# Mixture-of-experts stages: gathered rows turned by DMA transposes of fp16 parts instead of by TensorE and two splits

## The chip, the core and the metric

The kernel runs on one NeuronCore of a Trainium2 chip. The metric is the device time of one execution in microseconds (us). Before the change the median of three runs is 1289.78 us: the three are 1289.85, 1284.33 and 1289.78 us. Engines are called as in the profile: PE (TensorE matmuls), PEld (its weight loads), DVE (VectorE), ACT (ScalarE), POOL (GpSimd), SP (SyncE, which here only issues DMAs). A trailing q (SPq) means an engine's instruction queue.

## The reference

A block of four residual layers runs on 4 sequences of 1024 tokens of 128 features, in fp32: a single-head attention, an expert layer, an 8-head attention with rotary positions, and the same expert layer again. The change touches the expert layer alone:

```
k = int(2.0 * t / 8)                      # 256 tokens for each expert
probs = softmax(x_norm @ gate_w)          # (n, t, 8), then (n, 8, t)
g, m = top_k(probs, k)                    # each expert picks its own tokens
xin = x_norm[m]                           # gather rows
h = gelu(xin @ w1[e]) ; h = h @ w2[e]     # 128 -> 512 -> 128
out = zeros(n * t, d).at[m].add(g * h)    # scatter back, then bfloat16
x = x + out
```

With 4 sequences and 8 experts there are 32 pairs (sequence, expert). Below each pair is called a unit; each works on 256 rows.

## The kernel before

Precision comes from splitting: each fp32 operand of a matmul is held as an fp16 high part and an fp16 low part (the remainder), and a product is three fp16 matmuls (high*high, high*low, low*high) summed in PSUM.

The four layers are stages one after the other, each with its own `Block` of per-engine programs, and a barrier between. In front of each stage `raise_sems` lets SP add 8 to every semaphore of the stage, one instruction each, and clear those used again.

`ffn_route` (about 151 to 234 us in the profiled execution, and again at about 1025 to 1109) normalises x into `xs` (row of 128 features, and 8 further columns for the gate values, `ROW` = 136), makes the logits on PE, the softmax, and then lets DVE search each expert's threshold by many small rounds (`probe`: `tries`, three counting passes over `key`, a matmul, `found`). From the slots come the row numbers `idx`; the last DVE instruction of it starts at 233.81 us. Beside the search POOL writes the gate values into the rows of `xs` (L692), and SP stores `xs` to `xn` in HBM, four DMAs (L628).

`ffn_experts` runs the 32 units as a software pipeline. Each engine's order is written out by hand:

- POOL gathers the 256 rows of unit n by two indirect DMAs (L906) into `xg`, six buffers (`XB`), as soon as `y_lo` of unit n-6 is done.
- PE, for each unit n: `down(n)` (24 matmuls to `psY`, L937), `up(n + 2)` (12 matmuls of 256 columns to `psH`, L926), `turn(n + 3)` (two fp32 transposes of the gathered rows to `psX`, L917), `back(n)` (32 matmuls to `psA`, L954, that put the rows back at their places in the sequence by a 0/1 matrix `place`). `back(n)` waits for `y_lo` and `place` of unit n.
- ACT: `weigh(n)` (two activations `psY` to `y_hi`, scaled by the gate value, L988), `gelu(n + 2)` (`psH` to `hid`, L981), `cast(n + 3)` (`psX` to `xg_hi`, L976).
- DVE: `weigh_low(n)` (`y_lo`, two instructions, L1028), `places(n + 1)` (`place`, two, L1021), `split_high(n + 2)` (`hid_hi`, L1011), `low(n + 3)` (`xg_lo`, L1006), `split_low(n + 2)` (`hid_lo`, L1015). At the last unit of a sequence `close` copies `psA` to `rounded` (L1047), and at the third unit of the next one `finish` adds it to x (L1038), in the first expert stage followed by 8 statistics instructions (L172).
- SP only stores the output, in the second expert stage.

## Time and profile before

| | before |
|---|---|
| median of 3 runs | 1289.78 us (1284.33 to 1289.85) |
| the profiled execution's own time | 1284.61 us |
| its span in the trace | 1282.8 us |
| mean granted clock of PE over the span | 0.884 of full speed |
| PE busy | 954.0 us, 74% |
| DVE busy | 984.6 us, 77% |
| ACT busy | 674.2 us, 53% |
| POOL busy | 754.2 us, 59% |
| DMA queues' share of the 16 engines | 48.8% (hardware queue), 3.0% (gathers) |

The time of an execution is the span plus what lies around it, 1284.61 - 1282.8 = 1.8 us here. The busy shares are means over stages with different limits: the rotary attention (about 411 to 1025 us) has most of the work, and the change doesn't touch it. The clock column of a stretch reads 1.00 where PE is granted 2.4 GHz and 0.50 where it is granted 1.2 GHz. An idle time "<- X" means that the engine waited and X was what came last.

### The profile page before, as it was taken

What the parts mean: (1) busy time and instruction counts of PE and PEld (TensorE: products, weight loads), DVE (VectorE), ACT (ScalarE), POOL (GpSimd) and SP (SyncE); (2) the same over time, 40 slices, a digit from 0 to 9 for tenths busy, and PEclk for the clock granted to TensorE, in tenths of its full rate; (3) what the DMA queues carried; (4) which work ended last, traced back from release to release, by engine and by line L of the source; (5) the groups of instructions that cost most, each with busy time, mean ns of one, the idle gap of its engine ahead of it and who ended that gap; (6) DMA issues with size and microseconds to landing.
All of it is one profiled execution on the core that took longest, in us unless ns stands there. A gap on an engine that the chain in (4) does not pass through costs nothing. (4 is left out here: it accounts for less than half of the span.)

```text
span 1282.8 us, 28258 instructions
## 1 busy us (share of the span) xinstructions
PE 954.0 (74%) x10886; PEld 744.1 (58%) x10886; DVE 984.6 (77%) x2194; ACT 674.2 (53%) x1281; POOL 754.2 (59%) x406
## 2 busy tenths in 40 slices
PE   3555221499996579999899999998999630299997
PEld 1221120398896236666666667666767530199996
DVE  5598778578886448888988888888888668578876
ACT  2786220143341357777777878777877440044342
POOL 0364200444430499999999999999999000254450
PEclk9898555599999579999999999999999855599999
DMA  8000020111110139999999999999999720011111
GB/s 310 1 0 1 1 70 0 28 31 32 28 28 2 49 69 180 178 176 175 170 181 181 174 163 175 177 173 173 176 175 169 125 71 0 18 34 47 33 49 34
DMA packets 319524, 123.72 MB, mean 96 GB/s; under 512 B 292640, under 2 KB 310048, under 8 KB 319136
## 3 DMA queue, kind: packets, MB, share of 16 engines
q1 hardware_dynamic: 315296, 112.99, 48.8%
q0 software_dynamic: 4096, 8.92, 3.0%
q8 instruction: 88, 1.44, 0.5%
q14 instruction: 44, 0.36, 0.1%
HBM read 18.84 MB, written 6.55 MB: 20 GB/s over the span
## 5 line engine op out<-in xcount | busy, mean ns | idle before, releaser
L906 POOL DMA_INDIRECT xg<-xn,idx x128 | 142.8, 1116 | 260.4 <-DVE y_lo L1028 115.0
L1254 PE MATMUL psO<-v_hi,pT_hi 128*128 128x128 f16 x1152 | 202.5, 220 | 17.5 <-DMA pT_lo<-p_lo 14.6
L1262 DVE TENSOR_REDUCE nmax<-psS 128x1 f32<-128x1024 f32 (+7 forms) x256 | 182.3, 748 | 27.4 <-PE psS L1205 27.4
L1254 PE MATMUL psO<-v_hi,pT_lo 128*128 128x128 f16 x1152 | 202.4, 220 | 0.0
L1254 PE MATMUL psO<-v_lo,pT_hi 128*128 128x128 f16 x1152 | 202.3, 220 | 0.0
L1307 ACT ACTIVATE psS<-psS,nmax 128x1024 f32<-128x1024 f32 (+7 forms) x256 | 184.2, 723 | 12.7 <-DVE nmax L1262 12.6
L1270 DVE TENSOR_TENSOR p_lo<-psS,p_hi 128x1024 f16<-128x1024 f32 x144 | 173.3, 1203 | 0.1
L1315 ACT ACTIVATE p_hi<-psS 128x1024 f16<-128x1024 f32 x144 | 147.2, 1022 | 4.9 <-DMA pT_lo<-p_lo 4.3
L1203 PE MATMUL psS<-qk_hi,qk_hi 128*128 128x512 f16 (+3 forms) x384 | 126.0, 328 | 31.1 <-POOL qk_lo L1481 20.2
L1472 POOL TENSOR_TENSOR turned<-straight,cos 128x1024 f32<-128x1024 f32 x48 | 113.0, 2354 | 54.9 <-ACT straight L1324 54.9
L1254 PEld LDWEIGHTS psO<-v_hi,pT_hi 128*128 128x128 f16 x1152 | 113.3, 98 | 33.2 <-DMA pT_lo<-p_lo 22.6
L954 PE MATMUL psA<-y_hi,place 128*128 128x128 f16 x1024 | 121.8, 220 | 13.8 <-DVE y_lo L1028 12.9
L1203 PE MATMUL psS<-qk_lo,qk_hi 128*128 128x512 f16 (+3 forms) x384 | 125.9, 328 | 0.0
L1203 PE MATMUL psS<-qk_hi,qk_lo 128*128 128x512 f16 (+3 forms) x384 | 124.2, 328 | 0.0
L954 PE MATMUL psA<-y_lo,place 128*128 128x128 f16 x1024 | 121.2, 219 | 0.0
L1254 PEld LDWEIGHTS psO<-v_lo,pT_hi 128*128 128x128 f16 x1152 | 113.4, 98 | 8.9
L1478 POOL TENSOR_TENSOR qk_hi<-turned,swapped 128x1024 f16<-128x1024 f32 x48 | 115.6, 2408 | 3.8
L1285 DVE SCALAR_TENSOR_TENSOR y<-psO,rinv,y 128x128 f32<-128x128 f32 x224 | 70.5, 346 | 60.2 <-issue 58.1
L988 ACT ACTIVATE y_hi<-psY,xg 128x128 f16<-128x128 f32 x128 | 40.0, 363 | 144.2 <-PE psY L937 144.2
L1474 POOL TENSOR_TENSOR swapped<-swapped,sin 128x1024 f32<-128x1024 f32 x48 | 113.2, 2358 | 1.8 <-DMA swapped<-straight 1.8
L1254 PEld LDWEIGHTS psO<-v_hi,pT_lo 128*128 128x128 f16 x1152 | 113.4, 98 | 0.0
L1479 POOL TENSOR_TENSOR turned<-turned,swapped 128x1024 f32<-128x1024 f32 x48 | 112.8, 2351 | 0.0
(230 smaller groups left out, 2885.9 us busy)
## 6 DMA issues: line engine op xcount, KB each, us to landing
swapped<-straight SPq DMA_DIRECT2D x96, 256.0 KB, 4.3
xn<-xs SPq DMA_DIRECT2D x8, 544.0 KB, 5.6
w_raw<-in_w SPq DMA_DIRECT2D x2, 2048.0 KB, 10.5
pT_lo<-p_lo SPq DMA_TRANSPOSE x144, 3.5
x<-in_x SPq DMA_DIRECT2D x4, 512.0 KB, 5.2
xg<-xn,idx POOLq DMA_INDIRECT x128, 2.7
pT_hi<-p_hi SPq DMA_TRANSPOSE x128, 3.7
out<-x SPq DMA_DIRECT2D x4, 512.0 KB, 3.2
```

The source lines that it names most:

```text
L906: pool.indirect_dma_start(xg[n % XB][:, c, :], None, xn_dram, bass.IndirectOffsetOnAxis(ap=idx[:, c, n:n + 1], axis=0)).then_inc(s_xg[n % ...
L954: last = pe.matmul(psA[h][:, t * P:(t + 1) * P], place[n % 2][:, c, at:at + P], r[n % 2][:, c, :], start=(u == 0 and t == 0 and c == 0 and ...
L1203: pe.matmul(bank[:, base + c:base + end], l[r][1 + g][:, rows], rr[r][0][:, c:end], start=(i == 0), stop=(i == 2 and end < width))
L1254: last = pe.matmul(psO[:, z * P:(z + 1) * P], p[:, at + i, :], v[r][:, i, cols], start=(i == 0 and m == 0), stop=(i == q and m == 2))
L1262: last = nc.vector.reduce_max(nmax[:, u, z:z + 1], bank_of(u)[:, columns(at, q)], AX_X, negate=True)
L1270: nc.vector.tensor_tensor(p_lo[r][:], bank_of(u)[:], p_hi[r][:], ALU.subtract).then_inc(s_lo, 1)
L1307: last = nc.scalar.activation(tile, tile, ACT.Exp, bias=nmax[:, u, z:z + 1], scale=1.0, accum_out=rowsum[:, u, z:z + 1])
L1315: nc.scalar.activation(p_hi[r][:], bank_of(u)[:], ACT.Copy).then_inc(s_hi, 1)
L1472: nc.gpsimd.tensor_tensor(from_cos[:], straight[p % 2][:], w["cos"][:], ALU.mult).then_inc(s_pool, 1)
L1474: nc.gpsimd.tensor_tensor(from_sin[:], from_sin[:], w["sin"][:], ALU.mult).then_inc(s_pool, 1)
L1478: nc.gpsimd.tensor_tensor(hi[:], from_cos[:], from_sin[:], ALU.add).then_inc(s_pool, 1)
L1479: nc.gpsimd.tensor_tensor(from_cos[:], from_cos[:], from_sin[:], ALU.add).then_inc(s_pool, 1)
```

## The change

In `ffn_route` the stored row no longer is the 128 fp32 features. `rows` (again 136 words of 4 bytes) takes 128 fp16 high parts, 128 fp16 low parts and the 8 fp32 gate values. `xs` becomes a plain tile of 128 features for each row. ACT makes the high parts by four copies behind its `Exp`, POOL the low parts by four subtractions, one behind each of its four gate instructions, and SP stores the four sequences one by one when their low parts are there.

In `ffn_experts` PE's `turn`, ACT's `cast` and DVE's `low` go, with `psX`, `xg_hi` and `xg_lo`. Instead SP issues two DMA transposes for each unit, from a buffer of `xg` seen as fp16 to one of four buffers `xgT`. They wait for the gather, and for `up` of unit n-4 that read the buffer before. `up(n)` waits for the transposes and reads the two parts from `xgT`. The output stores move between the transposes in SP's program. Two semaphores more are raised ahead of `ffn_route`, one more ahead of `ffn_experts`.

The diff, cut to its core (left out: new semaphore names, and `xs[:, i, 0:P]` written as `xs[:, i, :]`):

```diff
@@ -577,7 +577,8 @@
-        xs = sb("xs", [P, NT, ROW])
+        xs, rows = sb("xs", [P, NT, P]), sb("rows", [P, NT, ROW])
+        parts = rows[:].bitcast(F16)
@@ -622,10 +624,10 @@
         with nc.Block() as block:
             @block.sync
             def _(sp):
-                need(sp, s_gates, B)
                 for b in range(B):
-                    xs_done(sp, b)
-                    sp.dma_start(xn_tiles[:, b * T:(b + 1) * T, :], xs[:, b * T:(b + 1) * T, :]).then_inc(s_xn, 16)
+                    need(sp, s_low, b + 1)
+                    need(sp, s_gates, b + 1)
+                    sp.dma_start(xn_tiles[:, b * T:(b + 1) * T, :], rows[:, b * T:(b + 1) * T, :]).then_inc(s_xn, 16)
                 need(sp, s_xn, 16 * B)
 
             @block.tensor
@@ -689,8 +691,12 @@
 
                 need(pool, s_pairs, 1)
                 for b in range(B):
-                    nc.gpsimd.tensor_scalar(xs[:, b * T:(b + 1) * T, P:ROW].rearrange("p (q h) e -> p q h e", h=HALVES),
+                    tiles = slice(b * T, (b + 1) * T)
+                    nc.gpsimd.tensor_scalar(rows[:, tiles, P:ROW].rearrange("p (q h) e -> p q h e", h=HALVES),
                                             by_tile(pairs[:], b), 1.0 / WS, None, op0=ALU.mult).then_inc(s_gates, 1)
+                    need(pool, s_high, b + 1)
+                    nc.gpsimd.tensor_tensor(parts[:, tiles, P:2 * P], xs[:, tiles, :], parts[:, tiles, 0:P],
+                                            ALU.subtract).then_inc(s_low, 1)
 
             @block.scalar
             def _(act):
@@ -717,6 +723,9 @@
+                for b in range(B):
+                    xs_done(act, b)
+                    nc.scalar.activation(parts[:, b * T:(b + 1) * T, 0:P], xs[:, b * T:(b + 1) * T, :], ACT.Copy).then_inc(s_high, 1)
@@ -864,25 +873,24 @@
-    XB = 6
+    XB, TB = 6, 4
...
         xg = [sb(f"xg{i}", [P, CH, ROW]) for i in range(XB)]
-        xg_hi, xg_lo = ([sb(f"xg_{n}{i}", [P, CAP], F16) for i in range(2)] for n in ("hi", "lo"))
+        xgT = [sb(f"xgT{i}", [P, CH, 2, P], F16) for i in range(TB)]
-        psX = ps("psX", [P, 512])
         s_xg = [sem(f"gathered{i}", swdge=True) for i in range(XB)]
-        s_xT, s_xhi, s_xlo, s_h, s_gelu = sem("xg_T"), sem("xg_hi"), sem("xg_lo"), sem("h"), sem("gelu")
+        s_turned, s_h, s_gelu = [sem(f"turned{i}") for i in range(TB)], sem("h"), sem("gelu")
@@ -910,20 +918,13 @@
-                def turn(n):
-                    pe.wait_ge(s_xg[n % XB], 16 * CH * (n // XB + 1))
-                    need(pe, s_xlo, n)
-                    for c in range(CH):
-                        last = pe.transpose(psX[:, c * P:(c + 1) * P], xg[n % XB][:, c, 0:P], w["ident"][:])
-                    last.then_inc(s_xT, 1)
-
                 def up(n):
-                    need(pe, s_xlo, n + 1)
+                    need(pe, s_turned[n % TB], 16 * CH * (n // TB + 1))
                     need(pe, s_gelu, n - 1)
                     for f in range(FC):
                         col = (n % E * FC + f) * P
-                        for i, (l, r) in enumerate(((net.hi, xg_hi), (net.hi, xg_lo), (net.lo, xg_hi))):
-                            last = pe.matmul(psH[n % 2][:, f * CAP:(f + 1) * CAP], l["w1"][:, col:col + P], r[n % 2][:],
+                        for i, (l, part) in enumerate(((net.hi, 0), (net.hi, 1), (net.lo, 0))):
+                            last = pe.matmul(psH[n % 2][:, f * CAP:(f + 1) * CAP], l["w1"][:, col:col + P], xgT[n % TB][:, :, part, :],
@@ -956,25 +957,16 @@
-                turn(0)
                 for n in range(LOOK):
                     up(n)
-                    turn(n + 1)
                 for n in range(UNITS):
                     down(n)
                     if n + LOOK < UNITS:
                         up(n + LOOK)
-                    if n + LOOK + 1 < UNITS:
-                        turn(n + LOOK + 1)
                     back(n)
 
             @block.scalar
             def _(act):
-                def cast(n):
-                    need(act, s_xT, n + 1)
-                    need(act, s_h, n - 1)
-                    nc.scalar.activation(xg_hi[n % 2][:], psX[:, 0:CAP], ACT.Copy).then_inc(s_xhi, 1)
-
@@ -1046,10 +1030,8 @@
-                low(0)
                 for n in range(LOOK):
                     split_high(n)
-                    low(n + 1)
@@ -1071,12 +1050,24 @@
+                def turn(n):
+                    sp.wait_ge(s_xg[n % XB], 16 * CH * (n // XB + 1))
+                    need(sp, s_h, n - TB + 1)
+                    for c in range(CH):
+                        sp.dma_start_transpose(xgT[n % TB][:, c, :, :], xg[n % XB][:].bitcast(F16)[:, c, 0:2 * P]).then_inc(s_turned[n % TB], 16)
+
+                def store(b):
+                    need(sp, s_added, 2 * b + 2)
+                    sp.dma_start(out.rearrange("(t p) c -> p t c", p=P)[:, b * T:(b + 1) * T, :],
+                                 net.x[:, b * T:(b + 1) * T, :]).then_inc(s_out, 16)
+
+                for n in range(UNITS):
+                    turn(n)
+                    if out is not None and n >= E and n % E == E - 1:
+                        store(n // E - 1)
                 if out is not None:
-                    out_tiles = out.rearrange("(t p) c -> p t c", p=P)
-                    for b in range(B):
-                        sp.wait_ge(s_added, ONE + 2 * b + 2)
-                        sp.dma_start(out_tiles[:, b * T:(b + 1) * T, :], net.x[:, b * T:(b + 1) * T, :]).then_inc(s_out, 16)
-                    sp.wait_ge(s_out, ONE + 16 * B)
+                    store(B - 1)
+                    need(sp, s_out, 16 * B)
```

On PE, in the middle of the pipeline, between the last matmuls of an `up` (`psH`) and the first of a `back` (`psA`), stood before (semaphores in brackets):

```order
492 L926 MATMUL psH_214<-xg_hi_195,w_hi 128x256
493 L926 MATMUL psH_214<-xg_lo_197,w_hi 128x256
494 L926 MATMUL psH_214<-xg_hi_195,w_lo 128x256
495 L917 MATMUL psX<-ident,xg_192 128x128 [waits xg_lo_226,gathered4_222]
496 L917 MATMUL psX<-ident,xg_192 128x128
497 L954 MATMUL psA_216<-y_hi_205,place_209 128x128 [waits place_234,y_lo_233]
498 L954 MATMUL psA_216<-y_lo_207,place_209 128x128
```

The same place of the changed kernel, one `down` to the next `back`:

```order
1121 L927 MATMUL psH_216<-xgT_198,w_hi 128x256 x2
1122 L927 MATMUL psH_216<-xgT_198,w_lo 128x256
1123 L927 MATMUL psH_216<-xgT_198,w_hi 128x256 x2
1124 L927 MATMUL psH_216<-xgT_198,w_lo 128x256
1125 L955 MATMUL psA_218<-y_hi_208,place_212 128x128 [waits place_237,y_lo_236]
1126 L955 MATMUL psA_218<-y_lo_210,place_212 128x128
```

The two `psX` rows between `up` and `back` are gone; `back` follows `up` and has the same two waits as before.

On DVE, one unit of the pipeline before, from `y_lo` to `y_lo` of the next unit:

```order
334 L1028 SCALAR_TENSOR_TENSOR y_lo_207<-psY,xg_189,y_hi_205 128x128 [waits y_hi_232]
335 L1028 SCALAR_TENSOR_TENSOR y_lo_207<-psY,xg_189,y_hi_205 128x128
336 L1021 TENSOR_SCALAR place_208<-iota,token 128x1024 [waits rows_back_235]
337 L1021 TENSOR_SCALAR place_208<-iota,token 128x1024
338 L1011 CAST hid_hi_201<-hid_199 128x1024 [waits y_231,gelu_228]
339 L1006 TENSOR_TENSOR xg_lo_196<-psX,xg_hi_194 128x256 [waits xg_hi_225]
340 L1015 TENSOR_TENSOR hid_lo_203<-hid_199,hid_hi_201 128x1024 [waits hid_hi_229]
341 L1028 SCALAR_TENSOR_TENSOR y_lo_206<-psY,xg_190,y_hi_204 128x128 [waits y_hi_232]
```

And one unit of the changed kernel:

```order
336 L1012 SCALAR_TENSOR_TENSOR y_lo_209<-psY,xg_193,y_hi_207 128x128 [waits y_hi_235]
337 L1012 SCALAR_TENSOR_TENSOR y_lo_209<-psY,xg_193,y_hi_207 128x128
338 L1005 TENSOR_SCALAR place_212<-iota,token 128x1024 [waits rows_back_238]
339 L1005 TENSOR_SCALAR place_212<-iota,token 128x1024
340 L995 CAST hid_hi_203<-hid_201 128x1024 [waits y_234,gelu_231]
341 L999 TENSOR_TENSOR hid_lo_205<-hid_201,hid_hi_203 128x1024 [waits hid_hi_232]
342 L1012 SCALAR_TENSOR_TENSOR y_lo_210<-psY,xg_194,y_hi_208 128x128 [waits y_hi_235]
```

`xg_lo` stood between `hid_hi` and `hid_lo`, which needs `hid_hi`; now the two follow each other directly.

On SP the expert stage had no instruction that moves data in its first run. Now its program begins with these (`gathered` are the gathers' semaphores, `h` counts finished `up`s):

```order
39 L1057 DMA_TRANSPOSE xgT_197<-xg_191 128x2x128 [waits gathered0_220]
40 L1057 DMA_TRANSPOSE xgT_197<-xg_191 128x2x128
41 L1057 DMA_TRANSPOSE xgT_198<-xg_192 128x2x128 [waits gathered1_221]
42 L1057 DMA_TRANSPOSE xgT_198<-xg_192 128x2x128
43 L1057 DMA_TRANSPOSE xgT_199<-xg_193 128x2x128 [waits gathered2_222]
44 L1057 DMA_TRANSPOSE xgT_199<-xg_193 128x2x128
45 L1057 DMA_TRANSPOSE xgT_200<-xg_194 128x2x128 [waits gathered3_223]
46 L1057 DMA_TRANSPOSE xgT_200<-xg_194 128x2x128
47 L1057 DMA_TRANSPOSE xgT_197<-xg_195 128x2x128 [waits h_230,gathered4_224]
```

The fifth unit is the first whose transposes wait for a buffer.

## Rows read from the trace of the kernel before

**Rows 1.** Busy times by stretch: start:end, length, then busy of each engine.

```profile
319.04:323.70 4.66, 4.66 (x74) 4.47 (x71) 3.55 (x8) 1.92 (x4) 2.04 (x3) 1.00 0.13 32
1262.99:1267.65 4.66, 4.61 (x71) 4.21 (x69) 3.52 (x8) 1.65 (x3) 0.00 (x0) 1.00 0.02 4
1267.65:1272.32 4.67, 3.31 (x60) 3.14 (x58) 2.60 (x5) 0.62 (x2) 0.00 (x0) 1.00 0.00 0
```

**Rows 2.** Timeline (start, length, instruction, idle before): a unit, then a later `back`.

```profile
320.58 0.62 ACT L988 ACTIVATE y_hi<-psY,xg 128x128 f16<-128x128 f32 x2 [2.06 <-PE psY L937]
321.23 0.61 DVE L1028 SCALAR_TENSOR_TENSOR y_lo<-psY,xg,y_hi 128x128 f16<-128x128 f32 x2 [0.80 <-ACT y_hi L988]
321.69 0.38 PE L917 MATMUL psX<-ident,xg 128*128 128x128 f32 x2
321.90 0.23 PE L954 MATMUL psA<-y_hi,place 128*128 128x128 f16 x1
...
401.10 0.23 PE L954 MATMUL psA<-y_hi,place 128*128 128x128 f16 x1 [1.36 <-DVE y_lo L1028]
```

**Rows 3.** Timeline of DVE: the two splits of `hid`, with `xg_lo` between and without.

```profile
392.82 0.69 DVE L1011 CAST hid_hi<-hid 128x1024 f16<-128x1024 f32 x1 [0.31 <-ACT hid L981]
393.76 1.22 DVE L1015 TENSOR_TENSOR hid_lo<-hid,hid_hi 128x1024 f16<-128x1024 f32 x1
...
397.48 0.69 DVE L1011 CAST hid_hi<-hid 128x1024 f16<-128x1024 f32 x1 [0.31 <-ACT hid L981]
398.21 1.23 DVE L1015 TENSOR_TENSOR hid_lo<-hid,hid_hi 128x1024 f16<-128x1024 f32 x1
```

**Rows 4.** Chain that ended last, second expert stage: `down` of units 9, 10, 12.

```profile
1168.32 1.34 PE psY L937 x24
...
1172.98 1.34 PE psY L937 x24
...
1182.62 1.34 PE psY L937 x24
```

**Rows 5.** Timeline, `back` of unit 27 in the first expert stage.

```profile
387.11 0.23 PE L954 MATMUL psA<-y_hi,place 128*128 128x128 f16 x1 [1.82 <-DVE y_lo L1028]
```

**Rows 6.** Chain that ended last, start of the second expert stage.

```profile
1114.84 0.70 PE psX L917 x2
...
1116.47 2.75 PE psH L926 x12
...
1121.38 2.76 PE psH L926 x12
...
1128.74 1.96 PE psA L954 x32
```

**Rows 7.** Busy times by stretch, start of the first expert stage (third number from the right: PE's clock).

```profile
247.00:251.00 4.00, 4.00 (x25) 3.25 (x26) 1.24 (x2) 1.26 (x2) 3.39 (x3) 0.50 0.21 52
251.00:257.00 6.00, 5.26 (x78) 4.84 (x77) 6.00 (x12) 1.96 (x5) 4.72 (x4) 0.99 0.16 37
```

**Rows 8.** DMA transposes of the rotary attention, 460 to 480 us, and the gathers' landing.

```profile
L1453 SPq DMA_TRANSPOSE pT_lo<-p_lo x3: 1291/1323/1358, 469.5 to 479.1; - x3
DMA to landing us min/median/max: 3.1/3.2/5.1
...
DMA to landing us min/median/max: 2.4/2.7/3.9
```

**Rows 9.** Timeline of DVE and POOL in the first attention: one copy twice, POOL's subtraction.

```profile
43.76 1.90 DVE L338 COPY vsum_b<-vsum 128x128 f32<-128x128 f32 x1
...
72.52 0.23 DVE L338 COPY vsum_b<-vsum 128x128 f32<-128x128 f32 x1
...
43.45 2.12 POOL L517 TENSOR_TENSOR w_lo<-w_raw,w_hi 128x1024 f16<-128x1024 f32 x1 [3.31 <-ACT w_raw L472]
```

**Rows 10.** Timeline of the first routing: POOL's gate values, and the search's first `tries`.

```profile
173.47 1.71 POOL L692 TENSOR_SCALAR xs<-pairs 128x64 f32<-128x64 f32 x4 [38.01 <-DVEq L768]
...
174.62 0.23 DVE L781 TENSOR_SCALAR tries<-steps,base 128x4 f32<-128x4 f32 x1
```

More of the change, by code:

```diff
@@ L602, in ffn_route @@
         s_xn, s_sub, s_exp, s_pairs, s_gates = sem("xn_dram"), sem("sub"), sem("exp"), sem("pairs"), sem("gates_in_rows")
+        s_high, s_low = sem("rows_high"), sem("rows_low")
         s_key, s_cnt, s_count = sem("key"), sem("cnt"), sem("count")
@@ L636, in turn @@
                     for t in range(T):
-                        last = pe.transpose(psT[b % 2][:, t * P:(t + 1) * P], xs[:, b * T + t, 0:P], w["ident"][:])
+                        last = pe.transpose(psT[b % 2][:, t * P:(t + 1) * P], xs[:, b * T + t, :], w["ident"][:])
                     last.then_inc(s_xT, 1)
@@ L703, in norm_x @@
                         i = b * T + t
-                        nc.scalar.activation(xs[:, i, 0:P], net.x[:, i, :], ACT.Identity, bias=shift[:, i:i + 1],
+                        nc.scalar.activation(xs[:, i, :], net.x[:, i, :], ACT.Identity, bias=shift[:, i:i + 1],
                                              scale=rstd[:, i:i + 1]).then_inc(s_xs[b % 2], 1)
@@ L733, in norm_x @@
                         i = b * T + t
-                        nc.vector.tensor_scalar(xs[:, i, 0:P], net.x[:, i, :], mean[:, i:i + 1], rstd[:, i:i + 1],
+                        nc.vector.tensor_scalar(xs[:, i, :], net.x[:, i, :], mean[:, i:i + 1], rstd[:, i:i + 1],
                                                 op0=ALU.subtract, op1=ALU.mult).then_inc(s_xs[b % 2], 1)
@@ L989, in weigh @@
                                              scale=weight(n, c)).then_inc(s_yhi, 1)
-                cast(0)
                 for n in range(LOOK):
                     gelu(n)
-                    cast(n + 1)
                 for n in range(UNITS):
@@ L998, in _ @@
                         gelu(n + LOOK)
-                    if n + LOOK + 1 < UNITS:
-                        cast(n + LOOK + 1)
             @block.vector
             def _(dve):
-                def low(n):
-                    need(dve, s_xhi, n + 1)
-                    nc.vector.tensor_tensor(xg_lo[n % 2][:], psX[:, 0:CAP], xg_hi[n % 2][:], ALU.subtract).then_inc(s_xlo, 1)
                 def split_high(n):
@@ L1061, in _ @@
                         split_high(n + LOOK)
-                    if n + LOOK + 1 < UNITS:
-                        low(n + LOOK + 1)
-                    if n + LOOK < UNITS:
                         split_low(n + LOOK)
```

## The prediction, made before the changed kernel ran

> **What bounds the kernel now.** I read the table of busy shares first, but a mean over four stages can't decide this: the change sits in the two expert stages (247 to 407 us and 1118 to 1278 us) and in the routing before each. So the next view was the busy times of one unit. In the middle of a stage PE is busy for all of 4.66 us of a 4.66 us unit, at clock 1.00, and DVE for only 3.55 [rows 1]. That looks like a stage bound by PE, in which every PE instruction removed is time won. The last three units contradict it. No `turn` is left for them, since there is nothing more to gather. The first of them still takes 4.66 us with `turn` gone, and the next takes 4.67 us with `turn` and `up` both gone and PE busy for only 3.31 us [rows 1]. So a second loop has the same length as PE's work, and it doesn't contain `turn`.
>
> The timeline shows it [rows 2]. `y_hi` starts at 320.58 when the last `psY` has come, `y_lo` at 321.23, and it ends at 321.84 (321.23 + 0.61). `back` starts at 321.90, 0.06 later. That is also the moment at which the transposes begun at 321.69 let it start. In a late unit without them `back` at 401.10 is 1.36 us of idle time after PE's last work, and what it waited for is `y_lo`. The loop is: `down` 1.34 us, then about 1.5 us until `y_lo` has passed through ACT and DVE, then `back` 1.79 us: 4.66 us. I compared the ends of `y_lo` and the starts of `back` in all 64 units: the distance is 0.05 to 0.07 us in each one.
>
> **The change part by part.**
>
> 1. PE's two transposes. They take 0.21 us of PE's time in a unit (321.69 to 321.90 [rows 2]). With them gone PE is through with `up` at 321.69, but `back` still waits for `y_lo` until 321.90. In the steady units the gain is 0.00 to 0.01 us each: 0. What is late next is the same `y_lo`.
>
> 2. ACT's `cast`. It runs behind `gelu`, and ACT is busy for 1.92 us of 4.66 [rows 1] and idle for 2.06 before `y_hi` [rows 2]. Gain: 0.
>
> 3. DVE's `xg_lo`. The distance from the start of `hid_hi` to that of `hid_lo` is 0.94 us with it (392.82 to 393.76) and 0.73 without (397.48 to 398.21) [rows 3], as `hid_lo` then meets the latency of `hid_hi` instead. So DVE wins 0.21 us in a unit. In steady units that goes into its idle 0.80 us before `y_lo` [rows 2]. It counts only where DVE is late. That is so in the units behind `close` and behind `finish`. There the distance from one `down` to the next rises from 4.66 to 4.98: two units from 1172.98 to 1182.62 are 9.64 = 4.66 + 4.98, where the unit before took 4.66 [rows 4]. In the first stage `finish` has the statistics too, and PE idles 1.82 us [rows 5]. These are 6 units in each stage, 12 in all. In each DVE has been running without a pause since `hid_hi`, so each gives back the 0.21: 12 x 0.21 = 2.5 us.
>
> 4. The start of a stage. Before: the gather has landed at 1114.8, then `psX` 1114.84, `up(0)` 1116.47, `up(1)` 1121.38 (held up by `xg_lo` of unit 1 behind `gelu` and `hid_hi` of unit 0), first `back` 1128.74 [rows 6]: 13.9 us. Now: landing, L for both transposes, then `up(0)` and `up(1)` without a gap, about 2.55 and 2.76 us, then from the end of `up(1)` (1121.38 + 2.76 = 1124.14) to `back` 4.60 us, less 0.21 for `xg_lo`. The sum is L + 9.7 us, and equal to before at L = 4.2 us. For L no row has this size. The nearest rows are transposes four times as large: 3.1 to 5.1 us from issue to landing, median 3.2, and 1.3 us of SP's time for each issue [rows 8]. The second of two then lands at 1.3 + 5.1 = 6.4 us at worst. The smallest landing of any transfer in my rows is 2.4, a gather [rows 8], taken as the lower end. I take 3.8: 3.2 plus half an issue. Gain 0.4 us in a stage (from a gain of 1.8 to a loss of 2.2), 0.8 for both.
>
> 5. The clock at the start. It reads 0.50 until 251 and 0.99 behind [rows 7], and before it rose PE had worked through from `up(1)` on, after an idle stretch behind `up(0)`. Now PE works through from `up(0)` on but idles up to 0.8 us before `down(0)`, as `hid_lo(0)` comes later than the end of `up(1)`. If the clock rises with `up(1)`, this saves 2.5 - 1.3 = 1.2 us in a stage. If it rises a unit later, `up(2)` and `back(0)` cost twice their 1.3 and 1.8, a loss of 3.1. I take 0 and keep both ends.
>
> 6. Steady transposes. Gathers of unit n are issued right behind `y_lo(n-6)`, `up(n)` runs just before `y_lo(n-2)`: four units, 18.6 us, less 1.5. Two gather issues, a landing of at most 3.9 and L up to 6.4 [rows 8] make 12 to 13. Cover left: 4 us. SP's issues are 2 x 1.3 = 2.6 us of 4.66, and the DMA engines are 0.13 busy [rows 1]. The output stores now in SP's queue wait for `finish`, and the transposes behind them are needed four units later. Cost: 0. If the cover were gone, each unit would be late by the excess.
>
> 7. The routing. ACT's four copies (1.0 us each) and POOL's four subtractions run from about 173.5 on. POOL's chain is 4 x (0.43 + 2.13) = 10.2 us [rows 9, 10], so the last low parts are there at about 184, the stores some 7 us later, and the gathers start at 236. All of this is hidden by 40 us. But it lies beside the search, which is serial on DVE, and here the trace speaks against the change. A copy of DVE that takes 0.23 us took 1.90 when it met such a subtraction of POOL (43.45 to 45.57), 1.67 us more [rows 9]. The search's `tries`, at 174.62 and then every 2.3 us [rows 10], is a small SBUF to SBUF instruction like that copy. At most each of the four subtractions holds one up: 4 x 1.67 = 6.7 us in a routing. At least none: 0. After the first wait the search falls in step with POOL's period of 2.56 us against its own 2.3, so I take one wait of 1.2 and some 0.3 behind it: 1.5 us, 3.0 for both routings.
>
> The Trainium skill, page "SBUF — State Buffer", section "Who interferes with whom", says that VectorE in a two-port mode and GpSimd share one port pair, that it is an exclusive lock, and that whoever comes second blocks for the whole instruction; a form with an accumulator and a reduction don't enter it. By that rule the counting passes are free and only `tries` and a few one-element instructions are held, one for each subtraction. The trace agrees with the lock on the copy above; that `tries` takes the pair no row shows.
>
> 8. Semaphores. Three more raises ahead of each pair of stages, each an instruction of SP on the path: under 0.05 us each as estimated from the 2.4 us in which all of a stage's some 40 are done. Cost 0.2.
>
> Sum: 0 - 2.5 - 0.8 + 0 + 3.0 + 0.2 = -0.1 us against the profiled execution's 1284.61 (span 1282.8 and 1.8 around it): 1284.5. That execution and one of the three runs lie near 1284.4, two runs near 1289.8, so the median is 0.4% above what the trace explains. Carried over to the median the sum is 1289.7; as the median of the changed kernel may fall on either of the levels 1284.5 and 1289.7, I say 1288.
>
> **Rivals.**
> (a) PE is the bound after all: 64 x 0.21 = 13.4 us more are won, 1288 - 13 = 1275. For it speaks PE's 4.66 of 4.66; against it the three units of [rows 1]. Chance 0.03.
> (b) The start wins and the search isn't touched: L = 2.4 and an early clock give 2 x (1.8 + 1.2) = 6.0, DVE's 2.5 more, routing 0: -8.3, so 1280. For it: `tries` has 3 elements in a row, which may keep it from taking what the copy took. Against it: L must be below anything seen for a transpose. With part of this, over 0.5% faster than before. Chance 0.18.
> (c) POOL's subtractions hold the search: 4 x 1.67 for each routing, 13.4, the start neutral, -2.5 and +0.2: +11, so 1299. It decides from the point where the eight subtractions cost more than 8.7 us together (6.4 beyond the 2.3 won elsewhere), 1.1 us each. For it: the copy's 1.67; against it: the search falls in step, and its counting passes are longer than its small instructions. Chance 0.12.
> (d) The change doesn't do what it says: `up` reading two parts of `xgT` with a step between is slower. Up to 0.2 us in a unit is then hidden by the time `turn` gave back. This needs no case of its own.
>
> **How the numbers follow.** What the measurement can tell from no change is about 0.5%, 6.4 us. The forecast, no change, has 0.67, with its own range from 1282 to 1292. Faster by over 0.5%: (a) and (b), 0.21. Slower by over 0.5%: 0.12, case (c). The range reaches from most of (b) to half of (c): 1279 to 1295.
>
> **What would show it.** In the changed trace: no `psX` rows; the unit still 4.66 us, with PE now idle 0.2 us before each `back`, waiting for `y_lo`; the units behind `close` and `finish` 4.77 instead of 4.98, and 0.2 us less idle in the first stage; transposes landing 2.4 to 5 us after issue, `up(1)` right behind `up(0)`; single `tries` up to 1.7 us long, or idle time before them, between 174 and 184 us, and POOL's low parts behind them at about 184. I am wrong if the steady unit is shorter than 4.6 us, if `up` in mid-stage waits for a transpose, or if the search is longer by more than 4 us.

## The result, and the profile after

The changed kernel takes 1289.40 us (median of 20 runs, 1286.49 to 1296.84), and the kernel before 1286.69 us in the 20 runs beside them (1281.51 to 1289.85). The ratio is 1.0027, with an interval from 1.0014 to 1.0040: slower by 3.5 us (1.8 to 5.2; the ratio compares runs taken side by side, and the two medians alone lie 2.7 us apart). This lies in the range forecast, but it is a slowdown that the measurement tells from nothing, where the forecast said no change and its sum -0.1 us.

The head of the page after (busy time, share, count):

```profile
span 1288.1 us, 27970 instructions
PE 944.5 (73%) x10758; PEld 728.3 (57%) x10758; DVE 975.6 (76%) x2130; ACT 663.9 (52%) x1225; POOL 762.0 (59%) x414
```

The engines lost what the diff takes from them: PE 9.5 us, DVE 9.0, ACT 10.3, while POOL gained 7.8. The span grew by 5.3. To find where, I cut both traces at the same instructions. A row is the sum of the two layers unless it says otherwise, in us:

| stretch | before | after | difference |
|---|---|---|---|
| first attention (not touched, ahead of the change) | 153.25 | 151.96 | -1.3 |
| routing up to the search | 42.75 | 42.76 | 0.0 |
| **the two searches** | 70.01 | 73.84 | **+3.83** |
| search to the first gather | 53.98 | 54.48 | +0.5 |
| first gather to the first `back` | 35.65 | 34.66 | -1.0 |
| rest of the expert stages | | | -2.4 |
| rotary attention (not touched) | 613.62 | 619.26 | +5.6 |

In the code that was changed the account is +0.95 us (515.93 to 516.88). The rest stands in code that wasn't. These are one trace of each kernel; the section on the mixed kernels shows how far such a table may be trusted, and its row "first gather to the first `back`" doesn't hold over several traces.

**The unit.** Stretches of one unit: mid-stage, then the first of the last three; these answer to [rows 1] (same columns).

```profile
318.96:323.62 4.66, 4.61 (x72) 4.22 (x69) 3.32 (x7) 1.65 (x3) 2.02 (x3) 1.00 0.26 56
1263.61:1268.27 4.66, 4.61 (x72) 4.22 (x69) 3.20 (x7) 1.65 (x3) 0.00 (x0) 1.00 0.10 28
```

The timeline of one unit after (PE, ACT and DVE, answering to [rows 2]):

```profile
320.50 0.62 ACT L980 ACTIVATE y_hi<-psY,xg 128x128 f16<-128x128 f32 x2 [2.33 <-PE psY L938]
...
321.15 0.61 DVE L1012 SCALAR_TENSOR_TENSOR y_lo<-psY,xg,y_hi 128x128 f16<-128x128 f32 x2 [1.00 <-ACT y_hi L980]
...
321.50 0.27 PE L927 MATMUL psH<-xgT,w_lo 128*128 128x256 f16 x1
321.82 0.23 PE L955 MATMUL psA<-y_hi,place 128*128 128x128 f16 x1
...
400.21 0.23 PE L955 MATMUL psA<-y_hi,place 128*128 128x128 f16 x1 [1.36 <-DVE y_lo L1012]
```

The transposes are gone and the unit is 4.66 us as before. `y_lo` ends at 321.76 and `back` starts 0.06 later. The last matmul of `up` starts 0.32 before `back`, and one of the twelve takes 0.11 of PE's time, so PE now stands still for 0.2 us. It gained the 0.21 us and spends it on the same wait.

**The units behind `close`** (chain that ended last; [rows 4] before):

```profile
1165.19 1.34 PE psY L938 x24
...
1174.62 1.35 PE psY L938 x24
```

Two units take 9.43 = 4.66 + 4.77, where they took 9.64.

**The start of the second stage** (chain; [rows 6] before):

```profile
1119.44 2.56 DMA xg<-xn,idx
1123.26 2.73 DMA xgT<-xg
1126.04 2.76 PE psH L927 x12
```

The gather lands at 1122.00 and `up(0)` starts at 1126.04: L is 4.0 us. All 128 transposes, from the source view of their line (issue time in ns min/median/max; last row in us):

```profile
L1057 SPq DMA_TRANSPOSE xgT<-xg x128: 1167/1246/2214, 241.1 to 1258.7; - x128
...
DMA to landing us min/median/max: 2.3/2.5/4.3
```

**The search.** Timeline of POOL and DVE at the start of the first search ([rows 9, 10] before, where these four `tries` take 0.23 each; from the fifth on they take 0.29 in both kernels):

```profile
172.64 2.13 POOL L698 TENSOR_TENSOR rows<-xs,rows 128x1024 f16<-128x1024 f32 x1
173.34 1.45 DVE L790 TENSOR_SCALAR tries<-steps,base 128x4 f32<-128x4 f32 x1
174.83 0.48 DVE L794 TENSOR_SCALAR_CACHE_REDUCE reached<-key,tries 128x256 f16<-128x256 f32 x1
...
175.30 2.12 POOL L698 TENSOR_TENSOR rows<-xs,rows 128x1024 f16<-128x1024 f32 x1
175.63 0.47 DVE L794 TENSOR_SCALAR_CACHE_REDUCE reached<-key,tries 128x256 f16<-128x256 f32 x1
177.00 0.16 DVE L800 TENSOR_REDUCE found<-found 128x1 f32<-128x5 f32 x1
177.19 0.25 DVE L790 TENSOR_SCALAR tries<-steps,found 128x3 f32<-128x3 f32 x1
177.95 2.12 POOL L698 TENSOR_TENSOR rows<-xs,rows 128x1024 f16<-128x1024 f32 x1
179.44 0.66 DVE L790 TENSOR_SCALAR tries<-steps,found 128x3 f32<-128x3 f32 x1
180.60 2.12 POOL L698 TENSOR_TENSOR rows<-xs,rows 128x1024 f16<-128x1024 f32 x1
182.09 0.15 DVE L806 COPY base<-found 128x1 f32<-128x1 f32 x1
182.28 0.47 DVE L790 TENSOR_SCALAR tries<-steps,found 128x3 f32<-128x3 f32 x1
```

The first `tries` ends at 174.79, as the subtraction under it does (174.77). The counting passes aren't held: the one right behind takes 0.48 and the one at 175.63, under the next subtraction, 0.47. Nor are the reduction at 177.00 (0.16) and the copy of one element at 182.09 (0.15), which take as long without a subtraction beside them. What each of the four takes beyond 0.23 is 1.22 + 0.02 + 0.43 + 0.24 = 1.91 us, the whole difference between the searches (36.92 and 35.00).

### The profile page after: what moved, and what is told of

Its sections match the earlier page's. It is cut to its first block and busy times, and to the rows that moved or that the text cites. A ratio compares the mean times of both kernels' runs of the same rounds, so it can differ in the third digit from the quotient of the medians.

```text
span 1288.1 us, 27970 instructions
## 1 busy us (share of the span) xinstructions
PE 944.5 (73%) x10758; PEld 728.3 (57%) x10758; DVE 975.6 (76%) x2130; ACT 663.9 (52%) x1225; POOL 762.0 (59%) x414
## 5 line engine op out<-in xcount | busy, mean ns | idle before, releaser
L914 POOL DMA_INDIRECT xg<-xn,idx x128 | 133.4, 1042 | 253.5 <-DVE y_lo L1012 121.4
L1245 PE MATMUL psO<-v_hi,pT_hi 128*128 128x128 f16 x1152 | 205.9, 222 | 18.5 <-DMA pT_lo<-p_lo 15.3
L1245 PE MATMUL psO<-v_lo,pT_hi 128*128 128x128 f16 x1152 | 205.8, 222 | 0.0
L1245 PE MATMUL psO<-v_hi,pT_lo 128*128 128x128 f16 x1152 | 205.8, 222 | 0.0
L1298 ACT ACTIVATE psS<-psS,nmax 128x1024 f32<-128x1024 f32 (+7 forms) x256 | 184.2, 723 | 14.5 <-DVE nmax L1253 14.4
L955 PEld LDWEIGHTS psA<-y_hi,place 128*128 128x128 f16 x1024 | 98.5, 98 | 33.2 <-DVE y_lo L1012 33.2
```

Source lines behind the costliest of these rows:

```text
L914: pool.indirect_dma_start(xg[n % XB][:, c, :], None, xn_dram, bass.IndirectOffsetOnAxis(ap=idx[:, c, n:n + 1], axis=0)).then_inc(s_xg[n % ...
L955: last = pe.matmul(psA[h][:, t * P:(t + 1) * P], place[n % 2][:, c, at:at + P], r[n % 2][:, c, :], start=(u == 0 and t == 0 and c == 0 and ...
L1245: last = pe.matmul(psO[:, z * P:(z + 1) * P], p[:, at + i, :], v[r][:, i, cols], start=(i == 0 and m == 0), stop=(i == q and m == 2))
L1298: last = nc.scalar.activation(tile, tile, ACT.Exp, bias=nmax[:, u, z:z + 1], scale=1.0, accum_out=rowsum[:, u, z:z + 1])
```

## The experiments

Two theories at first. **S**: the loss is the subtractions beside the search. **A**: most of it is the untouched attention, and taking S away doesn't bring it back.

### Without the subtractions

ACT writes stand-ins for the low parts (x scaled by 2^-12 instead of the remainder), and POOL is free of them.

```diff
-                    nc.gpsimd.tensor_tensor(parts[:, tiles, P:2 * P], xs[:, tiles, :], parts[:, tiles, 0:P], ALU.subtract).then_inc(s_low, 1)
+                    nc.scalar.activation(parts[:, b * T:(b + 1) * T, P:2 * P], xs[:, b * T:(b + 1) * T, :], ACT.Copy, scale=2.0 ** -12).then_inc(s_low, 1)
```

> The changed kernel, but the low parts are made by ACT as scaled copies of the rows (so they are not the remainders) and POOL's four subtractions are gone. Theory A (POOL's subtractions hold the search's tries): each search is back from 36.9 to 35.0 us between the first tries and the first 'above', no tries is longer than 0.3 us, and the time is 3.8 us below the changed kernel's: against the kernel before about 0.0 (ratio 1.0000, the changed kernel having 1.0027). Rival B (the loss sits in the rotary attention, 5.6 us longer in the profiled execution of the changed kernel, because something of the expert stages carries over): searches shorter too, but the time stays at least 2 us above before (ratio 1.002 or more) and the attention lasts about 619 us again.

Measured 1285.27 us, ratio 1.0000 (0.9980 to 1.0019). The searches take 34.99 and 35.00, and the first four `tries` 0.23 each, as before:

```profile
177.34 0.23 DVE L788 TENSOR_SCALAR tries<-steps,base 128x4 f32<-128x4 f32 x1
```

The 3.83 us are the subtractions', shown in the trace. The times agree with it (a ratio 0.0027 below the changed kernel's, 3.5 us, each ratio uncertain by 0.0013 to 0.002). The attention of this trace took 616.3 us, but its execution was 2.8 us above the median of this kernel's runs, so that length isn't the usual one.

### The subtractions in eight pieces each

```diff
-                    nc.gpsimd.tensor_tensor(parts[:, tiles, P:2 * P], xs[:, tiles, :], ...
+                    for i in range(b * T, (b + 1) * T):
+                        last = nc.gpsimd.tensor_tensor(parts[:, i, P:2 * P], xs[:, i, :], parts[:, i, 0:P], ALU.subtract)
```

> The changed kernel with each of POOL's four subtractions of 1024 elements cut into eight of 128. Theory A (a lock held for the whole instruction): tries then waits for at most one of about 0.3 us, so the search is 35.2 to 36.0 us instead of 36.92. Rival E (POOL's use of the port takes bandwidth for as long as it works, whatever the size): the search stays at 36.9 or grows, since POOL now works longer.

Ratio 1.0011 (0.9988 to 1.0035). The search is 35.62, so 0.62 above the one alone instead of 1.92, though POOL needs 3.14 us for eight pieces instead of 2.13. A piece is 0.4 us long, and no `tries` was held for more than 0.25 (this one for 0.21):

```profile
175.36 3.14 POOL L699 TENSOR_TENSOR rows<-xs,rows 128x128 f16<-128x128 f32 x8
...
180.98 0.44 DVE L791 TENSOR_SCALAR tries<-steps,found 128x3 f32<-128x3 f32 x1
```

So DVE waits for the end of the one POOL instruction that it meets, and the price follows its length. The trace shows that; the time (between those of the kernel before and the changed one) can't tell the two apart.

### The parts made early by POOL

POOL copies and subtracts as soon as a sequence is normalised, ahead of the search; ACT's four copies go.

> The changed kernel with both parts of the rows made by POOL ahead of the softmax (a copy and a subtraction for each sequence as soon as its normalised rows are there), none by ACT, so that POOL only writes gate values during the search. Theory A: each search 35.0 us; POOL's 4 x (1.2 to 2.1 + 2.1) us end at about 172 to 175, so the first tries may still be held once, and DVE's normalising of the third sequence (8 instructions of 0.34 us) may be held by 1 to 2 us, which the wait for ACT behind it hides in part. Time 2 to 4 us below the changed kernel: ratio to before 0.9995 to 1.001. Rival B: ratio 1.002 or more, attention about 619 us.

Ratio 1.0066 (1.0042 to 1.0089), where I had expected 0.9995 to 1.001: worse. The searches are clean (34.99), but the routing ahead of them grew from 21.4 to 25.4 us each. Timeline of DVE and POOL:

```profile
157.88 2.13 DVE L744 TENSOR_SCALAR xs<-x,mean,rstd 128x128 f32<-128x128 f32 x8
160.08 1.04 POOL L695 CAST rows<-xs 128x1024 f16<-128x1024 f32 x1 [22.12 <-DVE xs L744]
160.12 1.01 DVE L755 SCALAR_TENSOR_TENSOR gate_lo<-gate,gate_hi 128x8 f16<-128x8 f32 x1
161.06 6.61 DVE L744 TENSOR_SCALAR xs<-x,mean,rstd 128x128 f32<-128x128 f32 x8
161.19 2.19 POOL L697 TENSOR_TENSOR rows<-xs,rows 128x1024 f16<-128x1024 f32 x1
```

`gate_lo` ends at 161.13, where POOL's copy ends (161.12), and the eight normalising instructions behind it take 6.61 us beside POOL and 2.13 alone. With `gate_lo` that is 5.3 us more of DVE's time, of which 4.0 arrive at the search, since DVE had waited for ACT behind it; more than the 1.9 that each search had lost.

### `psY` in two banks, the parts late but ahead of the search

If `y_lo` bounds the unit, then letting its first half start when the first half of `down` is done must shorten the unit, up to PE's own work (4.66 - 0.21 = 4.45). The bank that `psX` left makes room for it.

```diff
-        psY = ps("psY", [P, 512])
+        psY = [ps(f"psY{i}", [P, 512]) for i in range(CH)]
...
-                    last.then_inc(s_y, 1)
+                        last.then_inc(s_y, 1)
...
-                    need(act, s_y, n + 1)
+                        need(act, s_y, CH * n + c + 1)
...
-                    need(dve, s_yhi, CH * (n + 1))
+                        need(dve, s_yhi, CH * n + c + 1)
```

> The changed kernel with psY in two PSUM banks (the second is the one that psX had), so that ACT and DVE start on the first half of y when its 12 matmuls are done. Theory A (the unit of 4.66 us is the loop down, y_hi, y_lo, back; the transposes' 0.21 us were hidden behind it): the loop's wait falls from 1.52 to about 0.9 us, below the 1.31 us of 'up', so PE becomes the bound with 4.45 us for a unit: 0.21 us in some 50 units, 10 us less than the changed kernel, ratio to before 0.995. Rival C (PE is slower for another reason, for example reading the two strided parts, and the unit stays): units stay at 4.66 us, ratio 1.0027.

> The edits of the two runs before together. Theory A: the gains add, 3 + 10 us below the changed kernel, ratio to before 0.9925 (0.991 to 0.995). Rival B or C: one of the two is missing from it.

> Like the run with both edits (parts made by POOL ahead of the softmax, psY in two banks), but POOL starts only when DVE's normalising of the third sequence is through, so that its instructions lie beside DVE's subtractions from PSUM. Theory A (a POOL instruction holds DVE's instructions that use two SBUF inputs or the two-port form, and those alone): the stretch from the routing's first DVE instruction to tries is 21.4 to 22 us, not 25.4; the search 35.0; against the changed kernel -3.8 for the searches and -8.1 for the two banks, ratio to before about 0.993 (0.991 to 0.996). Rival D (POOL holds any DVE instruction with an SBUF operand): the stretch stays at 24 to 26 us and the ratio at 0.999.

With two banks alone 1280.92, ratio 0.9963 (0.9944 to 0.9983); with the early parts too 0.9993 (0.9972 to 1.0014), where I had expected 0.9925, because the early parts cost 4 us in each routing instead of gaining. The third has POOL's copies and subtractions start only when DVE's normalising is over, so that they meet PSUM work that they don't hold (`xT_lo` 1.23 us as ever), and are done before the search: 1277.76, ratio **0.9947** (0.9926 to 0.9967). It beats both kernels: searches 35.03 and 35.04, routing ahead of them 21.4 and 21.2.

A unit with two banks, by its busy times:

```profile
320.50:324.94 4.44, 4.44 (x71) 4.30 (x69) 3.33 (x7) 1.76 (x3) 1.89 (x3) 1.00 0.23 50
```

4.44 us, PE without a pause: now it is bound by PE, and `back` starts 0.36 after `y_lo` has ended. This shows both what bound the unit (`y_lo`) and what the freed PE time is worth once that is gone. Two banks in the kernel before weren't run; that they would gain nothing there is argued from PE's 4.66 busy us of 4.66 [rows 1]. I had counted 10 us for both stages and got 3.3 and 4.9. Two reasons stand in the trace. The units behind `close` and `finish` are set by DVE's own work: 4.66 + 4.77 became 4.44 + 4.99, the same 9.43, which holds for 12 units of each stage. And in the first stage PE's clock fell once behind the wait at `finish`:

```profile
304.00:308.00 4.00, 2.15 (x27) 1.75 (x24) 3.97 (x13) 1.76 (x3) 0.00 (x0) 1.00 0.28 49
308.00:312.00 4.00, 3.79 (x46) 3.80 (x47) 2.77 (x5) 0.00 (x0) 2.89 (x2) 0.67 0.14 34
312.00:316.00 4.00, 4.00 (x56) 3.86 (x54) 1.96 (x5) 1.76 (x3) 1.50 (x2) 0.90 0.15 33
```

Two units took 12.74 us there instead of 11.11, 1.6 more.

### Is the rest in the attention?

Both kernels without the rotary attention (one call left out, so the output isn't the block's):

> The kernel before with the rotary attention left out (routing and experts run twice, one behind the other). It removes the 613 to 619 us whose length varies most from one execution to the next; the reference for the next run. Expected: about 1286.5 - 614 = 672 us.

> The changed kernel with the rotary attention left out. Theory A (the change costs what the stages' lengths show: searches +3.8, gathers' start +0.5, starts of the experts -1.0, units behind close and finish -2.4): 1 us (0 to 2) longer than the short kernel before. Rival B (the measured 3.5 us are in the stages that both short kernels keep, for example ahead of the profiled span or in the first attention): 3 to 4 us longer. If A holds here, what is left of the 3.5 us is in the rotary attention or is scatter.

670.92 and 671.17 us: +0.25 (five runs each, 670.14 to 671.44 and 670.09 to 672.19), uncertain by some 1.1 us as estimated from these ten times. Their traces have +0.9 in the stages of the change. That is less than the 3.5 (1.8 to 5.2) of the whole kernels, so it looked as if a part needed the attention to appear; how much, these numbers leave open.

What in the new expert stages could do that to it? PE's missing work, DMA transposes, a delay ahead of it:

```diff
+                    if n + LOOK + 1 < UNITS:
+                        for c in range(CH):
+                            pe.transpose(psX[:, c * P:(c + 1) * P], w["wo"][:, c * P:(c + 1) * P], w["ident"][:])
```

> The changed kernel with two fp32 transposes (of a constant tile, to the free PSUM bank, read by none) put back on PE at the place of 'turn', 0.21 us in each of the first 29 units of a stage. Theory A (the loop over y_lo hid them): the units stay at 4.66 us and the times within 0.2% of the changed kernel's, ratio to before 1.002 to 1.0035. Rival (PE bound after all, and the changed kernel lost 12 us elsewhere): units 4.87 us and 12 us more, ratio 1.012.

> The kernel before, to which SP's two DMA transposes for each unit are added (of a constant fp16 tile to a tile that none reads; SP waits for the gather and for xg_lo of the unit). All of the kernel before stays. Theory A (the loop, the search and the starts explain the change; transposes by themselves cost nothing): stages as before, noting nothing but scatter, ratio 1.000 (0.998 to 1.002). Rival B (the 2 to 2.5 us that the stages' lengths don't explain come from the transposes ahead of the rotary attention, which itself issues 272 of them from the same queue): ratio 1.0015 to 1.002 and the attention at 616 us or more instead of 613.6.

> The kernel before, unchanged, as a kernel under test: a second profile of it, and the scatter of the comparison itself. Theory A' (the rotary attention's length is scatter from execution to execution, 610.7 to 619.3 us in the seven profiles of changed kernels so far): ratio 1.000 and an attention anywhere from 611 to 619 us. Rival B: the attention within 1 us of 613.6 again, below most of the changed kernels'.

The first is the changed kernel with idle fp32 transposes on PE, the second the kernel before with idle DMA transposes, the third the kernel before again. Ratios 1.0017 (1.0002 to 1.0032), 1.0008 (0.9994 to 1.0023), 1.0004 (0.9987 to 1.0020); attentions 616.1, 611.9 and 612.2 us. The first answers a question about the unit as well: with 0.21 us of PE work put back into it the unit stays at 4.66 to 4.67 us, so that time was indeed hidden behind `y_lo`. On the attention one trace each says little, as will be seen: 616.1 lies among the changed kernel's lengths and 611.9 and 612.2 among the old one's. Then one, three and five `reduce_max` of DVE (some 1.1 us each) behind the first expert stage:

```diff
+                if out is None:
+                    for i in range(1):
+                        nc.vector.reduce_max(hid[0][:, i:i + 1], w["cos"][:], AX_X)
```

> The kernel before with one DVE reduction of 1024 elements (1.2 us, read by none) at the end of its first expert stage, so that the rotary attention starts 1.2 us later and nothing else changes. In three profiles of kernels with the old experts the attention took 613.6, 612.2 and 611.9 us, in eight of kernels with the new ones 610.7 to 619.3. Theory F (its length hangs on when it starts against the steps in which PE's clock is granted): the attention changes by more than the 0.2 us of a repeated profile in its later part, to anywhere from 611 to 619 us, so the time moves by -1 to +7 us for 1.2 us of delay. Rival G (something that the new experts leave behind lengthens it): the attention stays at 612 to 613.6 us, and the time grows by 1.2 us.

> The same with three reductions, 3.5 us. Theory F: an attention of some other length in 611 to 619 us; rival G: 612 to 613.6 us and 3.5 us more in time (ratio 1.0027).

> The same with five reductions, 5.8 us. Theory F: an attention of some other length in 611 to 619 us; rival G: 612 to 613.6 us and 5.8 us more in time (ratio 1.0045).

> The changed kernel with one such reduction at the same place, 1.2 us. Theory F: the attention leaves 619.3 us and comes out anywhere in 611 to 619, with the clock above 0.98 in its main part if it is short. Rival G: it stays above 615.

Ratios 1.0009 (0.9997 to 1.0021), 1.0034 (1.0019 to 1.0049), 1.0052 (1.0033 to 1.0072), and 1.0034 (1.0018 to 1.0049) for the changed kernel with one. The time rises by about the delay itself. The old kernel's attentions stay at 613.6, 613.8 and 613.0: no delay tried makes it as long as 619. The changed kernel's is 614.1 where it had been 619.3, so it didn't stay.

### Old and new layers mixed, and the changed kernel again

> The first expert layer (routing and experts) as before, the second as changed. Known parts, from the changed kernel's own stages: second search +1.9, gather +0.4, start -0.6, rest of the experts -1.2, so +0.5 us. Theory G (what the new first expert stage leaves behind lengthens the unchanged rotary attention): the attention is as in the kernel before, 612 to 614 us in the trace, and the time is before + 0.5 us (ratio 1.0004). Theory P (it hangs on the program as a whole, its length and where things lie, not on what ran ahead): the attention can come out anywhere from 611 to 619 us, in this kernel as in the next, and if it is long here, with old code ahead of it, G falls.

> The first expert layer as changed, the second as before. Known parts: first search +1.9, gather +0.1, start -0.4, rest -1.2, so +0.4 us. Theory G: the attention takes 615 to 619 us, and the time is before + 3.2 us (ratio 1.0025). Theory P: this program is as long as the one with the layers the other way round, so both have attentions that need not differ in G's sense; a long one there and a short one here would be against G outright.

> The changed kernel once more, beside the two mixed ones. Both theories: 1.0027 of the kernel before within its interval (1.0014 to 1.004); a second profile tells whether the attention's 619.3 us in the first profile is what this kernel always has (G and P: 615 to 619.5) or one draw of a spread (then 613 to 616 can come out too).

Ratios 1.0005 (0.9988 to 1.0023), 0.9998 (0.9979 to 1.0016) and 1.0024 (1.0006 to 1.0042). Three things follow. The searches add up: 36.90 only where the layer is new, 35.00 where it is old. The kernel with the old layer ahead of the attention has an attention of 620.3 us, the longest but one: a long attention doesn't need anything that the new first expert stage leaves behind. (The two ratios add up to less than the changed kernel's own, but each is uncertain by 0.0018, 2.3 us, so nothing follows from that.) And the changed kernel itself had 614.3 us this time, where it had 619.3: **the attention's length isn't fixed for a kernel but varies by 5 us between its executions.**

What varies can be read. Stretches of 4 us in the changed kernel's attention (third number from the right: PE's clock), then what PE waited for ahead of the drop:

```profile
488.00:492.00 4.00, 0.88 (x11) 0.46 (x9) 1.89 (x4) 1.36 (x5) 3.92 (x3) 0.95 1.01 194
492.00:496.00 4.00, 4.00 (x27) 2.35 (x26) 1.23 (x1) 0.55 (x2) 4.00 (x2) 0.63 0.41 78
```

```profile
491.60 0.58 PE L1194 MATMUL psS<-qk_hi,qk_hi 128*128 128x512 f16 x1 [3.12 <-POOL qk_lo L1472]
```

In the same place the kernel before kept PE busy and its clock:

```profile
492.00:496.00 4.00, 3.61 (x43) 2.69 (x41) 3.91 (x8) 2.75 (x7) 4.00 (x3) 1.00 1.30 160
```

PE waits 1.3 to 3.7 us some 14 to 18 times in an attention, for `qk_lo` on POOL, `p_lo` on DVE or a transpose of `p_lo`; behind some of these waits its clock falls to 1.2 GHz, mostly for 3.4 us. Between 70 and 590 us of the attention that happened 0, 2, 0, 1, 0 and 1 times in the six traces of old kernels (attentions 611.9 to 613.8), and 1 to 5 times in the others, 5 times in those with 616.3, 619.3, 620.3 and 620.9. A line through all 18 traces gives 0.8 us of length for each us at full speed that the clock lost in that part (correlation 0.80), so some 1.3 us for one drop of 3.4 us.

Is there a difference on average, then? Taking from each kernel's median the 1.8 us around the span and its own stages outside the two attentions leaves for these 767.4 to 769.0 us (mean 768.3) in the six kernels with old layers, 768.3 to 770.7 (mean 769.4) in the ten with new ones, 768.8 and 769.0 in the mixed ones. So about 1.1 us, not 5.6. As two traces of the same kernel differ by 1.3 us in the stages taken off (515.93 and 514.60), I don't call even that shown. The traces by themselves say more, 613.0 us for the rotary attention in the six old kernels and 615.7 in the ten new ones, but they flatter the old: their profiled executions took 1.5 us less than their kernels' medians, and those of the new ones 1.0 us more. And the first attention, which is over before any changed instruction runs, is 0.8 us longer in the traces of the new ones as well.

The stages of the change vary too, and here the table above misleads. From the first gather to the first `back` the traces show, in us:

| | layer as before | layer as changed |
|---|---|---|
| first expert stage | 17.9 to 18.2, mean 18.0 (8 traces) | 17.5 to 18.4, mean 17.9 (12) |
| second expert stage | 17.7 to 17.8 in four, 16.4 to 16.5 in four, mean 17.1 | 17.1 to 18.2, mean 17.6 (12) |

The old layer's four short starts are those where PE's clock stood at 1.00 by `up(1)`. These two rows are `up(1)` of the second stage, in the kernel before and in the same kernel again:

```profile
1121.40:1124.00 2.60, 2.60 (x13) 1.93 (x14) 1.06 (x1) 0.00 (x0) 2.28 (x2) 0.50 0.13 32
1119.95:1121.25 1.30, 1.30 (x13) 1.18 (x14) 1.02 (x1) 0.00 (x0) 1.30 (x1) 1.00 0.20 54
```

The trace that the table rests on happened to have the slow one. On average the starts are 0.4 us longer with the change (35.1 to 35.5), not 1.0 shorter. Taken over two traces each, the stages of the change come to 515.3 us before (515.93, 514.60) and 517.3 after (516.88, 517.66): about +2.0, not +0.95, and that lies inside the measured 1.8 to 5.2.

## Why the prediction was right or wrong

1. **PE's transposes, gain 0**: right. The unit is 4.66, PE idles 0.2 before `back`, the unit keeps its length when that PE work is given back, and the two-bank kernels turn the same 0.21 us into time by removing `y_lo`'s wait.
2. **`cast`, gain 0**: right; `y_hi` starts when `psY` is there.
3. **`xg_lo`, -2.5 in 12 units**: right; 4.98 became 4.77, and the rest of the stages is 2.4 shorter.
4. **Start, -0.4 each**: -0.41 and -0.58 in the two traces compared, with L 4.0 where I took 3.8. By luck: over all traces the starts are 0.2 shorter and 0.5 longer, so about +0.4 together against my -0.8.
5. **Clock, 0**: between its two ends, but not 0 for the comparison. I took the clock of before from one trace, at its late rise; in four of eight old second stages it rose about 5 us earlier, which saves 1.3 us, and in no new one did it rise that early. The new layer's starts of 17.1 to 17.7 us are those where it rose 11.0 to 12.7 us after the first gather, those of 17.8 to 18.4 where it rose at 13.6 to 14.4. This is what step 4 missed.
6. **Steady transposes, 0**: right. No `up` in mid-stage waits for one.
7. **Search, +1.5 each**: the mechanism right (`tries` held to the end of POOL's instruction, counting passes free), the size too small: 1.92 each. I expected one wait of 1.2 and then step with POOL, 0.3. The first was 1.22, but the third and fourth still cost 0.43 and 0.24, as two rounds of the search aren't of equal length. Together +0.8 us against the sum. Not all the small instructions that I had counted were held: the copy of one element met a subtraction and took its usual 0.15.
8. **Semaphores and the way to the first gather, +0.2**: +0.1 and +0.4, so 0.5; +0.3 against the sum. I had counted the raised semaphores alone (at 0.06 us each by the trace, not under 0.05) and nothing between the search's end and the gather. Whose the 0.4 of the second stage is stays open: the mixed kernel with the old layer there took 28.1 us for this stretch, longer than the changed kernel's 27.6.

So three terms of the sum failed: step 7 by +0.8 (the search: 3.8 measured for 3.0), steps 4 and 5 by +1.2 (the starts with their clock: about +0.4 for -0.8), and step 8 by +0.3. With what the runs showed the sum is 0 - 2.4 + 0.4 + 3.8 + 0.5 = +2.3 us instead of -0.1. That is a slowdown inside the measured 1.8 to 5.2, without any help of the attentions. That I called it "no change" has a second reason: I took 0.5%, 6.4 us, as what a measurement can tell, and twenty runs of each resolved 1.7 us either way.

The other 1.2 us, up to the 3.5 at the middle of the interval, are not shown to exist. The forecast took untouched code as fixed, and it isn't: it varies by 5 us in single executions. The times of before could have warned me. Its three runs lay on both sides of a 5 us gap, and I read that as two levels to choose between; most of its twenty runs lie in or below that gap (from 1281.5 on). If the attentions are longer on average with the change, the cause stays open: a delay lengthened no old kernel's attention, nor did idle DMA transposes, the new first stage isn't needed for a long one, and the place of the code in the larger or shorter program wasn't tested.

Of the rivals, (a) is excluded by the unit of 4.66; (b) had L too low and the search untouched; (c) priced each subtraction at 1.67, measured 0.48 on average. Of (d) nothing shows: `up` takes 1.32 us, where I had counted 1.3.

## What to carry to other kernels

Before taking work from the busiest engine, look at how its queue behaves in the iterations where that work is already absent: three late units told that 13 us of PE time were worth nothing until `y_lo` was let go earlier. Work given to an "idle" POOL isn't free while DVE runs a serial chain with instructions that POOL can hold; place it beside DVE's PSUM work, or cut it into short pieces. And when a change is worth less than half a per cent, compare stage by stage over several traces, the untouched stages first and the changed ones too, before naming a cause or calling a term right.

## What the runs showed of the hardware

- A POOL instruction that reads and writes SBUF held some SBUF-to-SBUF instructions of DVE to its own end, small and large: `tries` of 4 elements in a row took 1.45 us instead of 0.23, `gate_lo` 1.01 instead of 0.17, eight normalisings 6.61 instead of 2.13. DVE instructions that read PSUM (`xT_lo`, 1.21 to 1.23) and the counting passes (0.47 to 0.48) were not held, and neither were a reduction of five elements (0.16) and a copy of one (0.15), though they work in SBUF too. The Trainium skill, page "SBUF — State Buffer", section "Who interferes with whom", says that the port pair is an exclusive lock for the whole instruction; these rows agree, also for instructions of 3 and 4 elements.
- A DMA transpose of 128 x 256 fp16 costs SP 1.25 us to issue and lands 2.5 us after it is issued (medians of 128); three of four times the size took 1.32 and 3.2 [rows 8], and all 144 of that kind in the changed kernel's attention land in 3.5. SP's price is in the number, hardly in the size.
- PE's clock fell behind single waits of 1.9 to 3.7 us in the middle of work at full speed, mostly for 3.4 us, and one such fall cost about 1.3 us (the line through 18 traces) to 1.6 us (the two units behind `finish`). Not each such wait does it: the kernel before had one of 2.6 us in its attention and no fall, and which waits do it differs between executions of one kernel.
